# VectorE's half of the copy of A into Af, moved ahead of the subtraction at the end of a context

### Which function is being tuned?

```
cn = ln(context);  q = ln(layernorm(x)) @ Wq;  k, v = split(cn @ Wkv)
k, v = concat(null_kv, k), concat(null_kv, v)
attn = softmax(q*scale @ k^T + mask);  out = ln((attn @ v) @ Wo)
x = x + tanh(g_xattn) * out
x = x + tanh(g_ffn) * top1_moe(layernorm(x))      # 8 experts, gelu, 128 -> 512 -> 128
```

### What does the change do?

In slot 11 of each context that has a successor, VectorE's `a_half` (wait for the last `pv` of the context and for POOL to have read the old `Af`, then copy the second bank of `A`) stands ahead of `sub` in program order and not behind it. Nothing else is altered.

```diff
                         dve.tensor_reduce(mneg[:, :], mx4[:, np_].rearrange("q k t -> q t k"), AX, ALU.max,
                                           negate=True).then_inc(mneg_done, 1)
+                    if c == NC - 1 and f["main"] and f["prep"]:
+                        a_half(b, f["tail"])
                     if c == 9 and f["znext"] and f["main"]:
                         query_hi(b + 2, p)
                         low_half(b + 2, p, 1, X)
...
                         sub(*ahead(b, c))
                     if c == 10 and not f["main"]:
                         queries(b + 2, p, 0, early=True)
-                    if c == NC - 1 and f["main"] and f["prep"]:
-                        a_half(b, f["tail"])
                     if f["group"]:
```

### Where does the old version spend its time?

The page is one execution under the profiler, slowest core; times in us unless marked ns, Lnnn a source line. Parts: engine busy times, 40 slices in busy tenths (PEclk is TensorE's granted clock), DMA queues, the critical chain, the costliest instruction groups (busy, mean ns, idle before and its releaser), DMA issues.

```text
span 735.4 us, 14913 instructions
## 1 busy us (share of the span) xinstructions
PE 687.5 (93%) x5041; PEld 404.2 (55%) x5041; DVE 589.1 (80%) x1030; ACT 493.6 (67%) x622; POOL 387.8 (53%) x462
## 2 busy tenths in 40 slices
PE   3598989899989998999899989998999899899997
PEld 2445545455545554555455545554555455478886
DVE  3976979797979797979797979797977776877776
ACT  1416676667676766676767666767676777688885
POOL 6659276856464746364646463646464144747100
PEclk9759999999999999999999999999999999999999
DMA  5825091727161606061616060606020202110000
GB/s 157 181 71 57 1 131 38 117 53 76 36 77 34 85 25 85 25 80 31 83 28 85 25 85 25 85 25 85 26 43 25 43 26 59 26 27 2 14 2 14
DMA packets 73992, 40.33 MB, mean 55 GB/s; under 512 B 61309, under 2 KB 68501, under 8 KB 73957
## 3 DMA queue, kind: packets, MB, share of 16 engines
q1 hardware_dynamic: 73525, 39.77, 33.0%
q10 hardware_dynamic: 432, 0.10, 0.1%
HBM read 26.65 MB, written 0.52 MB: 37 GB/s over the span
## 4 chain that ended last, share of the span: by engine, by line
PE 84%; DVE 7%; issue 3%; ACT 2%; DMA 2%; POOL 1%; SPq 0%; DVEq 0%; ACTq 0%; POOLq 0%
PE S L1238 29%; PE A L1259 28%; PE X L1298 11%; PE S L1395 4%; PE A L1412 3%; DMA raw<-ctx_dram 2%; PE X L1412 2%; DVE PP L967 1%; PE X L1308 1%; PE A L1181 1%; PE X L1324 1%; PE X L1325 1%; PE X L1326 1%; PE X L1274 1%; PE X L1275 1%
## 5 line engine op out<-in xcount | busy, mean ns | idle before, releaser
L676 ACT ACTIVATE S<-S,mb 125x896 f32<-125x896 f32 x192 | 187.6, 977 | 170.4 <-PE S L1238 168.2
L967 DVE TENSOR_TENSOR PP<-S,PP 125x896 f16<-125x896 f32 x192 | 208.2, 1085 | 73.7 <-ACT PP L681 73.6
L1033 DVE TENSOR_REDUCE mx<-X 128x1 f32<-128x500 f32 x336 | 217.3, 671 | 24.8 <-PE X L1298 17.2
L1259 PE MATMUL A<-PP,z_hi 125*128 125x448 f16 x768 | 209.4, 354 | 15.8 <-issue 14.3
L681 ACT ACTIVATE PP<-S 125x896 f16<-125x896 f32 x192 | 175.7, 915 | 5.6
L1298 PE MATMUL X<-zTh,qh 128*128 128x500 f16 x336 | 131.2, 396 | 4.2 <-DVE mx L1033 1.6
L1259 PE MATMUL A<-PP,z_lo 125*128 125x448 f16 x384 | 124.0, 353 | 0.0
L1259 PEld LDWEIGHTS A<-PP,z_hi 125*128 125x128 f16 x768 | 74.8, 98 | 87.9 <-issue 20.2
L477 POOL TENSOR_TENSOR An<-Af,Rb 128x896 f32<-128x896 f32 x16 | 33.3, 2081 | 148.5 <-DMA Rb<-r_scratch 148.5
L1238 PE MATMUL S<-qh,zTh 128*128 128x448 f16 x384 | 105.3, 356 | 1.0 <-DVE PP L967 1.0
L1238 PE MATMUL S<-qh,zTl 128*128 128x448 f16 x384 | 105.2, 356 | 0.0
(11 more groups left out here) (205 smaller groups left out, 1135.2 us busy)
## 6 DMA issues: line engine op xcount, KB each, us to landing
raw<-ctx_dram SPq DMA_DIRECT2D x16, 750.0 KB
Rb<-r_scratch SPq DMA_DIRECT2D x16, 448.0 KB, 3.5
wst<-in_w_dram SPq DMA_DIRECT2D x16, 256.0 KB, 3.1
early<-in_Wkv_dram SPq DMA_DIRECT2D x2, 512.0 KB, 14.2
early<-in_Wq_dram SPq DMA_DIRECT2D x1, 512.0 KB, 5.6
Wo_s<-in_Wo_dram SPq DMA_DIRECT2D x1, 512.0 KB, 11.7
zTh<-z_hi SPq DMA_TRANSPOSE x32, 3.8
zTl<-z_lo SPq DMA_TRANSPOSE x32, 3.6
```

Source lines behind the costliest of these rows:

```text
L676: act.activation(s, s, ACT.Exp, bias=mb[:, p, c:c + 1]).then_inc(e_done, 1)
L967: dve.tensor_tensor(Pl[:, k, :].rearrange("p (a r) -> p a r", a=2), S[0:CK, 2 * (c % 2):2 * (c % 2) + 2, 0:HR], Ph[:, k, :].rearrange("p ( ...
L1033: dve.reduce_max(mx4[:, np_].rearrange("q k t -> q (k t)")[:, j:j + 1], X[:, j % 2, 0:KB], AX).then_inc(mx_red, 1)
L1259: ins = mm(A[:, a, 0:HR], z[:, p, c, :], q[:, k, a * HR:(a + 1) * HR], start=(c == 0 and n < 2), stop=(c == NC - 1 and n >= 4))
```

### How fast was the old version?

| | |
|---|---|
| runs timed | 741.58 us median of 3 (739.48 to 742.01) |
| profiled execution | 737.24 us, of which 735.4 us is the span from first to last instruction |
| granted TensorE clock, mean | 0.972 of full |
| busy | PE 687.5 us (93%), DVE 589.1 (80%), ACT 493.6 (67%), POOL 387.8 (53%) |
| the 16 contexts | about 57 to 645 us of the span; the experts follow |

### What happened to the run time?

The kernel now needs 2.5% less time.

| | before | after |
|---|---|---|
| median | 741.77 us (739.48 to 742.01, 4 runs) | 722.88 us (721.70 to 723.09, 4 runs) |
| ratio | | 0.9749, 95% interval 0.9727 to 0.9771 |
| profiled execution, span | 737.24, 735.4 us | 722.68, 720.9 us |
| mean granted clock of that execution | 0.972 | 0.979 |

The forecast was 727.4 us, the range 720.5 to 732.5. The median before is of four runs here, one more than above. The gain is 18.9 us where 14.2 were forecast; between the two profiled executions it is 14.56 (737.24 - 722.68).

A forecast was written before the change was run, and what follows sets the result against it. PE's own work was taken as the floor, so only its waits could be saved: 10.3 + 5.1 + 1.5 - 2.7 = 14.2 us, and 741.58 - 14.2 = 727.4 us, range 720.5 to 732.5.

The forecast's parts named there:

- Plain boundaries, 8 x 1.29: Eight context ends without a project: PE's 2.04 us wait goes, X 2 then waits for reduction 0; 10.3 us saved.
- The clock, 3 x 1.69: Half-clock stretches behind three of PE's eight plain-boundary waits vanish with those waits; 5.1 us saved, bounds nothing and the whole.
- The argument from boundary 3: At boundary 3 PE waited 1.53 us without the clock falling, so shorter waits were taken to keep it up.
- Project boundaries, 6 x 0.25: Six context ends with a project: take_y starts earlier, X 0's 0.25 us wait goes; 1.5 us saved, bounds 0 and 1.5.
- X 14 of body 2, given back 2.7: In body 2, X 14 waits for late-landing second transposes, costing 2.7 us of the gain; bounds 0 and 4.4.
- From the profile to the median: Timed median lay 4.34 us above the profiled execution; that difference was carried over unchanged, 741.58 - 14.2 = 727.4 us.
- a rival, at 0.12, with 724.0: Timed runs hold two or three more slow stretches than the profiled one and lose them all: 724.0 us, chance 0.12.
- The slower rival: Both copies out of A hold each other up, delaying exps_hi, sub, reduction 0 and X 2: 746.5 us, chance 0.02.
- The rows for a falling clock: Remaining PE waits still bring half clock: 729.1 us with one stretch, 732.5 with three, 742.6 with nine; chance 0.18.
- What X 0 waits for: Sign of a wrong prediction: X 0 comes to wait for transposes at plain boundaries, boundary 3 showing no room.

The follow-up runs named there:

- the fillers: Unneeded VectorE reductions added behind the sub at the eight plain boundaries of the changed kernel: 730.95 us with two, 742.74 us with three.

### Why was the prediction right, and where a term was off?

- **Plain boundaries, 8 x 1.29.** Right to the hundredth: a plain stretch fell from 35.88 to 34.59. The copy was in time, the sub did not move, and X 2 waits 0.69 (forecast 0.75) where X 0 is not late itself. With reduction 0 ahead of the sub the wait is gone, so the term's cause is shown too.
- **The clock, 3 x 1.69.** Right for the profiled execution: no slow stretch is left between 60 and 615 us, and neither the waits of 0.69 nor the 1.50 of X 14 bring one. The argument from boundary 3 was weaker than it looked: with 1.88 us that boundary did bring one in another execution.
- **Project boundaries, 6 x 0.25.** Right: 36.56 to 36.29, and X 0 has no wait. Doing the projects alone gave 1.6 us copy to copy, leaving them out cost 1.4.
- **X 14 of body 2, given back 2.7.** The mechanism was right, the size was not: it waited 1.50 us, and 1.03 in the second traced execution of the changed kernel. The wrong step is the landing, which I had left at 9.8 us; it took 8.5. With the expert loads out of the way there is no wait.
- **The sum on the profile.** From ACT's copy of context 0 to that of context 14 it is 509.91 us before (608.65 - 98.74) and 494.53 after (594.17 - 99.64): 15.4 us gained, and 10.3 + 5.1 + 1.5 - 1.5 = 15.4. The start-up before it was 0.9 us longer in the execution after, hence 14.56 between the two. That 14.2 came so close to it is partly luck: the 1.2 us less that X 14 gave back and the 0.9 us more of start-up nearly cancel.
- **From the profile to the median.** This is the step that failed, and it is why the gain is 18.9 and not 14.2. I carried the 4.34 us between profiled execution and median over as if they were constant. After the change median and profiled execution lie 0.20 apart. The runs of the 4.34 us themselves were not traced, and their clocks are not on record; in the kernel's traced execution of 741.46 us, 3.4 of the 4.2 us are two slow stretches more and 0.8 start-up, and the runs of 740.5 us and more have a clock of 0.966 to 0.969. The change takes such stretches too. This was written as a rival, at 0.12, with 724.0, and the traces and clocks speak for it.
- **The slower rival.** ACT's half took 0.52 us beside VectorE's copy, as before, and VectorE's 0.62 instead of 0.61, with 0.27 us of both at once (99.64 to 99.91). Two copies side by side out of two banks of A cost nothing that can be seen, as the Trainium skill (PSUM — Partial Sum Buffer, "Specifications (TRN2)") has it.
- **The rows for a falling clock.** The Trainium skill (TensorE: Matmul & The Clock Gate, "HAM oscillation") describes a kernel that falls back at each wait; the waits there are longer, about 3 to 5 us, so no run here tests that case. Here waits of 0.7 us in the contexts never did it, eight of 1.79 to 1.86 us in one execution did not, one of 1.88 did, and of those of 2.04 us three of seven did in one execution and four of six in another.
- **What X 0 waits for.** I had named it as what would make the prediction wrong: at boundary 3 X 0 now waits 0.72 us for zTh, before 0.33, and the chain has POOL and DMA in it. It costs nothing yet, since at that boundary it only takes the place of X 2's wait: the stretch is 34.59 us like the others. In the second traced execution of the changed kernel X 0 does not wait there.

### What carries over to other kernels?

An instruction that frees another engine's buffer should not stand behind one that waits for something else: VectorE had been idle for 1.9 us with the sums complete, and only the program's order kept the copy back. What such a move is worth is the gap less the next wait in the same queue (2.04 - 0.75), and a wait of about 2 us on TensorE can cost 1.7 us more than its length, in some executions and not in others. Where the timed runs lie above the profiled one, look at the clock of each run before the difference is carried over as a constant.

### What did the runs show of the hardware?

- Two traced executions of the same kernel have three and five stretches of 3.4 us at half clock in the contexts, at 1.69 us each; its runs lie between 737 and 742 us, those from 740.5 on with the lower clock.
- Waits of TensorE of up to 1.86 us in the contexts brought no half clock; of two of 1.88 and 1.90 us one did; of those of 2.04 to 2.05 us three of seven, four of six and, with the projects alone changed, three of six; and of seven of 2.28 to 2.44 us five. Which of them, no run explains. With the fillers, 0.58 us more of waiting at each of eight boundaries cost 11.8 us and not 4.6.
- Where the experts begin, less was enough: the clock fell at 640.4 in the kernel before and at 623.2 with the experts loaded later, behind a wait of 1.45 us that had another of 1.1 to 1.2 us some 3 us ahead of it. In the changed kernel such a pair brought none.
- Transposes that are issued 0.4 us behind a 750 KB load on SP's queue, and 2.3 us behind a load of 256 KB, land after 8.5 to 9.8 us; issued 5.7 us behind the 750 KB load, with no other in front, after 3.1.
